# Score maxima taken over pairs of keys, masks by ScalarE, two heads masked by VectorE, out-degrees summed elsewhere

## The chip, the cores and the metric

The kernel runs on one core of one Trainium2 chip. The metric is the device time of one execution in microseconds (us).

## The reference, cut to what matters

There are 3125 nodes with 128 features and 100,000 edges (src, dst), dst sorted. Four layers follow each other, each with a residual and a layer norm:

```python
x = layernorm(x + relu(deg**-0.5 * segsum((x[src] + rel[type]) @ W, dst) + x @ loop_weight))   # first layer
Q, K, V = relu(x @ wq + bq), relu(x @ wk + bk), x @ wv            # 8 heads of 16 features
att   = sum(Q[row] * K[col], per head)     # row, col: the edges and one loop per node
alpha = softmax of att over the edges of each row, with its maximum subtracted
x = layernorm(x + segsum(V[col] * alpha, row) + bias)             # attention
x = layernorm(x + (segsum((x * out_deg**-0.5)[src], dst) @ W2) * in_deg**-0.5)
x = layernorm(x + two graph convolutions with loops)              # last layers
```

The change is about the maxima: for each node and head the largest score over the keys it has an edge to.

## The kernel before

The 3125 nodes are held as 25 blocks of 128 (`SB`), cut for some loops into seven chunks of 4, 4, 4, 4, 3, 3 and 3 blocks (`CHUNKS`, `FIRST`). `m.at` is the matrix of edge counts, 128 partitions by 25 blocks by 3200 columns in bf16. Scores and layers are matmuls against it. 3136 columns are used (`NP`).

The program has six stages with a barrier between them: `edge_tables`, `count_edges` (the matrix), `first_layer`, `score_maxima`, `attend` and `conv_chain` (the last two layers). PSUM has eight banks of 512 f32. Each engine has its own instruction stream, in order, and the streams meet through semaphores (`wait_ge`, `then_inc`).

`first_layer` (L748) works by rounds, one per chunk. In round c TensorE sums chunk c over 25 steps u of three matmuls (L1003) and puts in, at fixed steps, the tasks of chunk c-1 and the turning of blocks of the count matrix. VectorE follows the same steps: u = 0 adds the sums up (L1135, it waits for `summed`), u = 4 to 7 form the row and its statistics (L1143 to L1159), u = 10 normalises (L1164, after GpSimd's root), u = 16 and 17 split the queries into three bf16 parts (L1117 to L1122), u = 20 and 22 the keys. ScalarE copies x0 (u = 0) and x1 (u = 12) into `xt`, rectifies queries and keys out of PSUM (u = 14 and 17) and evacuates the turned counts. GpSimd adds the loops to the counts (L1085). SP stores: per chunk six DMAs of query parts, six of key parts, values and the turned counts, in a written order. The ring of turned counts has three rows.

`score_maxima` (L1185): for each block b of 128 query nodes, for each of two parts of the keys (`PARTS`, 1536 and 1600 columns) and each of eight heads, TensorE writes the scores into one half of PSUM (four banks) by matmuls over 96 rows (L1238), six products of bf16 parts. Then it adds -1e30 wherever there is no edge by matmuls of a scaled identity with a 0/1 mask (L1244). VectorE reduces the half to a maximum per node (L1276) and frees it for head n+2. ScalarE makes the mask of a part in two passes (L1256, which also sums the out-degrees of the part through its accumulator, and L1259). GpSimd does nothing in it. Keys are loaded once, one DMA per head (L1220), queries once per block (L1216).

`attend` recomputes scores for weights: ScalarE takes the exponential (L1493), VectorE multiplies by the counts (L1522), TensorE sums (L1429). The maxima enter through three extra rows of the queries. `conv_chain` (L528) runs 21 groups of 75 matmuls (L610), with the small dense matmuls in between (L589).

Of the kernel before, what the change touches and what calls it, by code (L numbers as in the profile page):

```python
# [100 lines left out]
def edge_tables(nc, m, src, dst, typ, ends_d, t):  # L101

    with ExitStack() as ctx:
# [173 lines left out]
        def _(pe):  # L279
# [16 lines left out]
            nc.tensor.transpose(m.bank[7][0:1, 0:QP], worst[:, 0:1], m.ident[0:QP, 0:QP]).then_inc(ends_turned, 1)  # L296


def count_edges(nc, m, t):
# [4 lines left out]
    with ExitStack() as ctx:  # L304
# [223 lines left out]
def conv_chain(nc, m, x2, w2, w3a, b3a, w3b, b3b, out):  # L528
# [3 lines left out]
    with ExitStack() as ctx:  # L532
# [48 lines left out]
        def _(pe):  # L581
# [11 lines left out]
            pe.wait_ge(w_loaded, 80)  # L593
            for i in range(3 * NCH):
# [145 lines left out]
PARTS = ((0, 1536), (1536, NP))  # L740
FAR = -1.0e30
# [6 lines left out]
def first_layer(nc, m, ad, types, rel, aggr_d, x0, weight, loop_weight, wq, bq, wk, bk, wv, x1, qs, ks, vd):  # L748
# [4 lines left out]
    with ExitStack() as ctx:  # L753
# [899 lines left out]
```

## Time and profile before

| | |
|---|---|
| median of 3 runs | 2389.84 us (2389.68 to 2390.51) |
| profiled execution | 2387.75 us, span 2386.0 us |
| TensorE busy | 2037.4 us, 85% |
| VectorE busy | 1936.1 us, 81% |
| ScalarE busy | 1196.2 us, 50% |
| GpSimd busy | 322.8 us, 14% |
| mean granted TensorE clock | 0.971 |

Durations below come from the one profiled execution, the comparison from runs. PE is TensorE's matmuls, PEld its weight loads, DVE is VectorE, ACT ScalarE, POOL GpSimd, and SPq the issue of DMAs by SP. A group of rows names line, engine, operation and tiles (written<-read), the number of instructions, their busy time and mean duration, then how long the engine was idle before them and what ended that. An arrow in square brackets in a timeline says the same of one instruction.

### The profile page before, as it was taken

How to read it: one execution, taken by the hardware profiler on the slowest of the kernel's cores; microseconds unless marked ns; L12 is line 12 of the kernel's file. 1: busy time of each engine (PE TensorE's matmuls, PEld its weight loads, DVE VectorE, ACT ScalarE, POOL GpSimd, SP SyncE). 2: the span in 40 equal slices, each digit the busy share in tenths (PEclk: the TensorE clock that was granted, in tenths of full speed). 3: DMA queues.
4: the chain of work that ended last, by engine and by line, in shares of the span. 5: the costliest groups of instructions: out<-in, count | busy, mean ns of one | idle time of the engine just before them, and what ended most of it. 6: DMA issues, size and time to landing. Idle time of an engine off the chain costs nothing. (4 is left out here: it accounts for less than half of the span.)

```text
span 2386.0 us, 37407 instructions
## 1 busy us (share of the span) xinstructions
PE 2037.4 (85%) x12628; PEld 893.0 (37%) x12770; DVE 1936.1 (81%) x1989; ACT 1196.2 (50%) x1655; POOL 322.8 (14%) x437
## 2 busy tenths in 40 slices
PE   4777779995888888888888988889888989699998
PEld 3555555672333333333332222222222222255545
DVE  7999983333999999999998999999999999443222
ACT  4988884664222222222214878778787878100000
POOL 3555541110000000000000020201111010410000
PEclk9999999997999999999998999999999999899999
DMA  0000003676000000000003444444444443100000
GB/s 21 0 0 0 0 15 111 222 247 202 7 7 7 11 7 7 7 7 7 10 4 101 115 114 122 107 117 114 111 121 113 120 111 98 37 1 1 1 10 19
DMA packets 266225, 145.17 MB, mean 61 GB/s; under 512 B 169668, under 2 KB 261082, under 8 KB 266099
## 3 DMA queue, kind: packets, MB, share of 16 engines
q1 hardware_dynamic: 265244, 143.02, 21.6%
q8 instruction: 85, 1.39, 0.3%
q10 hardware_dynamic: 854, 0.42, 0.1%
q14 instruction: 42, 0.34, 0.0%
HBM read 103.40 MB, written 39.97 MB: 60 GB/s over the span
## 5 line engine op out<-in xcount | busy, mean ns | idle before, releaser
L1276 DVE TENSOR_REDUCE max_mx<-ps 128x1 f32<-128x1536 f32 (+1 forms) x400 | 682.8, 1782 | 17.3 <-PE ps L1244 17.3
L1522 DVE SCALAR_TENSOR_TENSOR counts<-counts,att_a 128x1792 f32<-128x1792 f32 x263 | 533.1, 2074 | 26.1 <-ACT counts L1493 26.1
L1493 ACT ACTIVATE counts<-ps 128x896 f32<-128x896 f32 x526 | 454.1, 916 | 110.9 <-PE ps L1420 109.9
L1420 PE MATMUL ps<-att_q,att_k 99*128 99x448 bf16 x1400 | 336.4, 364 | 29.7 <-issue 25.0
L1256 ACT ACTIVATE max_mask<-counts 128x1536 bf16<-128x1536 bf16 (+1 forms) x50 | 75.5, 1509 | 513.2 <-PE ps L1244 501.6
L1244 PE MATMUL ps<-max_mask,max_far 128*128 128x512 bf16 (+1 forms) x1345 | 323.4, 352 | 3.2 <-issue 0.2
L1429 PE MATMUL ps<-counts,att_v 128*32 128x448 f32 x2104 | 256.4, 559 | 44.8 <-DVE counts L1522 15.6
L491 ACT ACTIVATE counts<-ps 128x899 f32 x261 | 246.7, 945 | 41.8 <-PE ps L438 41.0
L1420 PEld LDWEIGHTS ps<-att_q,att_k 99*128 99x128 bf16 x1400 | 109.9, 99 | 356.9 <-issue 169.7
L1238 PE MATMUL ps<-counts,max_q 96*128 96x512 bf16 (+1 forms) x700 | 169.1, 358 | 70.0 <-DVE max_mx L1276 41.9
L610 PE MATMUL ps<-counts 128*128 128x512 bf16 (+1 forms) x1036 | 205.5, 358 | 21.1 <-POOL counts L637 20.4
L1238 PE MATMUL ps<-max_keys,max_q 96*128 96x512 bf16 (+1 forms) x700 | 167.2, 355 | 39.8 <-DVE max_mx L1276 39.7
L409 POOL TENSOR_TENSOR counts<-counts,hot 128x29 bf16 x261 | 161.3, 618 | 181.7 <-ACT hot L494 172.3
L1522 DVE SCALAR_TENSOR_TENSOR att_e<-att_e,att_a 128x1792 f32<-128x1792 f32 x87 | 181.4, 2085 | 4.5 <-ACT att_e L1493 4.5
L1244 PEld LDWEIGHTS ps<-max_mask,max_far 128*128 128x128 bf16 x1400 | 123.0, 98 | 144.5 <-issue 2.7
L1493 ACT ACTIVATE att_e<-ps 128x896 f32<-128x896 f32 x174 | 150.2, 916 | 31.3 <-PE ps L1420 31.1
L436 PE MATMUL ps<-hot 128*128 128x108 bf16 (+1 forms) x523 | 126.6, 253 | 42.7 <-DVE hot L343 37.1
L629 ACT ACTIVATE ch_aggt<-ps 128x512 f32<-128x512 f32 (+1 forms) x21 | 11.6, 552 | 301.2 <-PE ps L610 301.2
L434 PE MATMUL ps<-hot 128*128 128x192 bf16 (+1 forms) x474 | 137.7, 309 | 24.4 <-ACT hot L494 21.9
L610 PEld LDWEIGHTS ps<-counts 128*128 128x128 bf16 x1050 | 103.1, 98 | 119.1 <-DMA ch_bias<-in_L_gnn_b 20.3
L711 DVE TENSOR_TENSOR counts<-ps,loop_norm_s 128x512 f32<-128x512 f32 (+1 forms) x14 | 8.9, 634 | 142.2 <-PE ps L589 142.2
L1238 PEld LDWEIGHTS ps<-counts,max_q 96*128 96x128 bf16 x700 | 53.0, 98 | 185.5 <-DVE max_mx L1276 109.1
(210 smaller groups left out, 2386.1 us busy)
## 6 DMA issues: line engine op xcount, KB each, us to landing
att_k<-keys SPq DMA_DIRECT2D x175, 198.0 KB
att_v<-values SPq DMA_DIRECT2D x175, 128.0 KB
counts_turned<-counts SPq DMA_DIRECT2D x25, 784.0 KB, 4.8
att_a<-counts_turned SPq DMA_DIRECT2D x175, 112.0 KB
max_q<-queries SPq DMA_DIRECT2D x25, 192.0 KB, 3.0
att_q<-queries SPq DMA_DIRECT2D x24, 173.2 KB
queries<-fl_cuts SPq DMA_DIRECT2D x24, 128.0 KB
keys<-fl_cuts SPq DMA_DIRECT2D x24, 128.0 KB
```

The lines of the kernel that those rows point to most:

```text
L409: pool.tensor_tensor(column, column, shared[k % NSH], op=ALU.add).then_inc(added, 1)
L434: nc.tensor.matmul(win[:, 0:SA, ds(at, n)], row(h, u, 0), cols[:, 0:SA, :], start=z == 0, stop=z == G - 1)
L436: nc.tensor.matmul(win[:, SA:SB, ds(at, n)], row(h, u, 0), cols[:, SA:SB, :], start=z == 0, stop=False)
L491: nc.scalar.activation(m.counts[:, :, ds(base[k % LOADED] + 1, WG - 1)], group_window(k % 4)[:, :, 1:WG], ACT.Copy).then_inc(evac, 1)
L610: last = nc.tensor.matmul(bank_agg[i % 2][:, 0:n], pieces[k % 2][:, q, b, :], m.at[:, b, at:at + n], start=b + q == 0, stop=q == 2 and b = ...
L1238: nc.tensor.matmul(halves[n % 2][:, col - lo:col - lo + w], q[b % 2][:, h, :], kk[h][:, col:col + w], start=True, stop=False)
L1244: last = nc.tensor.matmul(halves[n % 2][:, col - lo:col - lo + w], far[:, :], mask[(NPT * b + part) % NM][:, col - lo:col - lo + w], start ...
L1276: v.tensor_reduce(mx[b % 2][:, h, part:part + 1], halves[n % 2][:, 0:hi - lo], axis=AX.X, op=ALU.max)\
L1420: last = nc.tensor.matmul(m.bank[2 * (n % NS) + z][:, 0:CW], k[i][:, 2 * h + z, :], q[:, 2 * h + z, :], start=True, stop=True)
L1429: last = nc.tensor.matmul(m.bank[2 * NS + d % 2][VW * z:VW * (z + 1), 0:CW], vv[d // 2 % DG][:, head, :], quad[(2 * SB * c + d) % NQ][:, z ...
L1493: nc.scalar.activation(e[n % NE][:, :, :], m.ps[:, 2 * (n % NS):2 * (n % NS) + 2, 0:CW], ACT.Exp).then_inc(exped, 1)
L1522: v.scalar_tensor_tensor(w, w, 1.0, a[i % DG][:, :].unsqueeze(1).to_broadcast([P, 4, CW]), op0=ALU.min, op1=ALU.mult).then_inc(weighed, 1)
```

## The change

Keys are taken in pairs. A chunk of 512 keys is two halves of 256 (384: 192, the last 320: 160), so 3136 keys are 1568 pairs, in parts of 768 and 800. For the two keys of a pair, after a mask `far` has been subtracted from each score (0 where there is an edge, a bound `limit` above every score where not), max(low, high) = high + relu(low - high).

Six heads are paired. TensorE forms the difference in `lows` from the keys' difference (`kd`, formed, split into bf16 parts and stored by the first layer) and subtracts the masks' difference; it forms `highs` as before with its mask. ScalarE rectifies `lows` into SBUF (`rise`), VectorE adds `highs` and takes the maximum in one fused `tensor_tensor_reduce`. The other two heads are lone: no mask matmuls, and VectorE subtracts the mask and takes the maximum, once for each half. ScalarE makes two masks per round from the counts, relu(limit - limit * count). GpSimd subtracts them in place (far_a becomes the difference), after the lone heads have read far_a. The bound `limit` comes from maxima of queries and keys that VectorE takes in the first layer. Out-degrees are summed by VectorE from `m.at`, 22 blocks in the first layer and three in the maxima. The maxima may be off by rounding, so the attention's cap on the weights goes from 1.0 to 1e30. The semaphores of `edge_tables` are kept past their stage and freed by `count_edges`. In `conv_chain` TensorE's wait for the weights and biases moves.

```diff
 # count_edges
+        nc.clear_and_free_semaphores(t.sems)
 # conv_chain, TensorE
-            pe.wait_ge(w_loaded, 80)
...
                     if b == EARLY and i:
+                        if i == 1:
+                            pe.wait_ge(w_loaded, 80)
                         rows(i - 1)
 # constants
-PARTS = ((0, 1536), (1536, NP))
+PAIR_W = (256, 256, 256, 256, 192, 192, 160)
+PARTS = ((0, PAIR_AT[3]), (PAIR_AT[3], PAIRS))
+PAIRED = 6
+ALONE_AFTER = (1, 3)
 # first_layer
+        gap = xt[0:PR, 0:2 * D]
+        gap_cuts = qk[1][0:PR, 0:3 * D].bitcast(BF16).rearrange("p (k n) -> p k n", k=3)
+        DEGREES_AT = (1, 11, 13, 18)
+        def store_gaps(eng, p):
+            eng.wait_ge(gap_cut, p + 1)
+            for g in range(NX):
+                eng.dma_start(kd[g * HD:(g + 1) * HD, :, PAIR_AT[p]:PAIR_AT[p + 1]].rearrange("r h n -> h r n"),
+                             gap_cuts[:, K_PIECES[g], 0:PAIR_W[p]]).then_inc(gap_stored, 16)
 # SP, per chunk
-                store_cuts(p, 1, ks, K_PIECES, k_cut, k_stored)
+                if p + 1 < NCH:
+                    store_cuts(sp, p, 1, ks, K_PIECES, k_cut, k_stored)
                 for i in range(lo + 2, hi):
                     store_turned(i)
+                if p + 1 < NCH:
+                    store_gaps(sp, p)
 # ScalarE, u == 0, u == 17, and after the last chunk
+                            act.wait_ge(gap_cut, p)
...
+                            act.wait_ge(gap_stored, 16 * NX * p)
...
+            store_cuts(act, NCH - 1, 1, ks, K_PIECES, k_cut, k_stored)
+            store_gaps(act, NCH - 1)
 # VectorE
+                    elif u in DEGREES_AT and p < NCH - 1 and lo + DEGREES_AT.index(u) < hi:
+                        i = lo + DEGREES_AT.index(u)
+                        v.wait_ge(looped, i + 1)
+                        v.tensor_reduce(m.out_norm[:, i:i + 1], m.at[:, i, 0:NP], axis=AX.X, op=ALU.add)
                     elif u == 16:
+                        v.tensor_reduce(tops[:, 0, p:p + 1], qk[0][:, 0:n], axis=AX.X, op=ALU.max).then_inc(topped_by_chunk, 1)
                     elif u == 20:
+                        v.tensor_reduce(tops[:, 1, p:p + 1], qk[1][:, 0:n], axis=AX.X, op=ALU.max).then_inc(topped_by_chunk, 1)
+                        v.wait_ge(v_made, p + 1)
+                        v.tensor_tensor(gap[:, 0:w2], qk[1][0:PR, 0:w2], qk[1][0:PR, w2:2 * w2], op=ALU.subtract)
+                    elif u == 23:
+                        v.wait_ge(k_cut, p + 1)
+                        split_gap(PAIR_W[p])     # four operations on 96 partitions
```

`score_maxima` is new in most of its lines. Rounds r are (block, part); the order of heads is (0, 6), (0, 7), then for each round h0, h1, the lone head 6 of round r+1, h2, h3, the lone head 7 of round r+1, h4, h5. Entry n uses `lows[n % 2]` and `highs[n % 2]`, two banks each.

```diff
 # SP: queries of block 0, keys of part 0 (lone heads first), queries of block 1, keys of part 1
+            for c0, c1 in key_pieces(part):          # ((0, 3),) and ((3, 4), (4, 6), (6, 7))
+                eng.dma_start(kk[h][:, z, ...], src).then_inc(loaded, 16)      # per half z
+                eng.dma_start(kk[h][:, 0, lo:hi], kd[0:KS, h, lo:hi]).then_inc(loaded, 16)   # paired: z = 0
 # TensorE, entry n = (r, h)
+                if n >= 2:
+                    if order[n - 2][1] < PAIRED:
+                        pe.wait_ge(risen, pairs_to[n - 1])
+                    else:
+                        pe.wait_ge(half_maxed, alones_to[n - 1])
+                (matmuls of q with kk[h][:, 0] into lows)
+                if pair:
+                    pe.wait_ge(far_gap_made, r + 1)
+                    (matmuls of minus with far_a into lows)
+                last.then_inc(half_scored, 1)
+                if n >= 2:
+                    pe.wait_ge(maxed, n - 1)
+                (matmuls of q with kk[h][:, 1], for pairs of minus with far_b, into highs)
+                last.then_inc(scored, 1)
 # ScalarE
+                    act.wait_ge(half_scored, n + 1)
+                    if k >= 2:
+                        act.wait_ge(maxed, pair_at[k - 2] + 1)
+                    nc.scalar.activation(rise(k, w), shaped(k, lows[n % 2][:, 0:w]), ACT.Relu).then_inc(risen, 1)
+                    if h == 0 and r + 1 < NR:
+                        make(r + 1, 0, far_a[(r + 1) % 2], far_a_made)
+                    if h == 1 and r + 1 < NR:
+                        make(r + 1, 1, far_b[(r + 1) % 2], far_b_made)
 # make, one pass per piece of the part
+                    last = nc.scalar.activation(o, a, ACT.Relu, bias=m.limit[:, :], scale=m.minus_limit[:, :])
 # GpSimd
+                pool.wait_ge(half_maxed, len(alone) * (r + 1))
+                pool.tensor_tensor(far_a[r % 2][:, 0:w], far_a[r % 2][:, 0:w], far_b[r % 2][:, 0:w], op=ALU.subtract)\
+                    .then_inc(far_gap_made, 1)
+            pool.wait_ge(maxed, NALL)
+            pool.memset(m.at[:, :, NP:ND], 0.0)
 # VectorE: paired (after risen and scored), lone (low half, then high half)
+                    v.tensor_tensor_reduce(out=rise(k, w), in0=shaped(k, high), in1=rise(k, w), scale=1.0, scalar=0.0,
+                                           op0=ALU.add, op1=ALU.max, accum_out=to).then_inc(maxed, 1)
+                    v.tensor_tensor_reduce(out=low, in0=low, in1=far_a[r % 2][:, 0:w], ..., op0=ALU.subtract,
+                                           op1=ALU.max, accum_out=...).then_inc(half_maxed, 1)
+                    v.tensor_tensor_reduce(out=high, in0=high, in1=far_b[r % 2][:, 0:w], ..., op0=ALU.subtract,
+                                           op1=ALU.max, accum_out=to).then_inc(maxed, 1)
+                if part == 0 and b and h == 1:
+                    gather(b - 1)
+                    if b % 4 == 0 and FIRST[NCH - 1] + b // 4 - 1 < SB:
+                        i = FIRST[NCH - 1] + b // 4 - 1
+                        v.tensor_reduce(m.out_norm[:, i:i + 1], m.at[:, i, 0:NP], axis=AX.X, op=ALU.add)
```

## Rows read from the trace of the kernel before

**Rows 1.** Windows over part of the first layer and of the maxima, columns first.
```profile
core 0: us, PE busy (x) PEld busy (x) DVE busy (x) ACT busy (x) POOL busy (x), PEclk, DMA share, GB/s
377.00:570.00 193.00, 175.05 (x1367) 114.86 (x1378) 63.72 (x168) 113.86 (x217) 26.58 (x41) 0.96 0.60 206
592.00:1270.00 678.00, 590.19 (x2721) 224.66 (x2773) 677.18 (x420) 150.67 (x141) 0.00 (x0) 1.00 0.03 7
```

**Rows 2.** Groups by shape, window 592 to 1270: busy us, mean ns | idle, releaser.
```profile
L1276 DVE TENSOR_REDUCE max_mx<-ps 128x1 f32<-128x1600 f32 x199 | 346.9, 1816 | 0.0
L1276 DVE TENSOR_REDUCE max_mx<-ps 128x1 f32<-128x1536 f32 x197 | 330.1, 1748 | 0.0
L1259 ACT ACTIVATE max_mask<-counts,max_one 128x1600 bf16<-128x1600 bf16 x24 | 39.1, 1628 | 0.8
L1259 ACT ACTIVATE max_mask<-counts,max_one 128x1536 bf16<-128x1536 bf16 x23 | 36.2, 1575 | 0.7
L1256 ACT ACTIVATION_READ_ACCUMULATOR max_mask<-counts 128x1 f32 x47 | 8.8, 186 | 0.0
```

**Rows 3.** Waits, window 592 to 1270: us in total, times, longest.
```profile
PEld ps L1238 <- DVE max_mx L1276: 226.7, 370, 0.9
```

**Rows 4.** Groups: window 380 to 570, then the page.
```profile
L1143 DVE TENSOR_TENSOR fl_y<-ps,in_norm_s 128x512 f32<-128x512 f32 x4 | 2.8, 692 | 17.8 <-PE ps L945 17.8
...
L1493 ACT ACTIVATE counts<-ps 128x896 f32<-128x896 f32 x526 | 454.1, 916 | 110.9 <-PE ps L1420 109.9
...
L1522 DVE SCALAR_TENSOR_TENSOR counts<-counts,att_a 128x1792 f32<-128x1792 f32 x263 | 533.1, 2074 | 26.1 <-ACT counts L1493 26.1
```

**Rows 5.** GpSimd lines by source: duration ns min/median/max.
```profile
L1085 POOL TENSOR_TENSOR counts<-counts,identb x25: 420/426/430, 393.6 to 542.4; 128x128 bf16<-128x128 bf16 x25
...
L1406 POOL TENSOR_TENSOR att_acc<-att_acc,counts x7: 1262/1274/1275, 1392.5 to 2035.4; 112x512 f32<-112x512 f32 x7
...
L1408 POOL TENSOR_TENSOR att_acc<-att_acc,att_mv x7: 1043/1982/1983, 1404.2 to 2039.3; 112x512 f32<-112x512 f32 x7
```

**Rows 6.** Chain that ended last: start us, us, what.
```profile
2076.89 10.74 PE ps L610 x49
2139.21 12.19 PE ps L610 x75
```

**Rows 7.** Timeline of DVE, one round of the first layer and the last.
```profile
393.59 0.69 DVE L1135 TENSOR_TENSOR fl_aggt<-counts,ps 128x512 f32<-128x512 f32 x1 [3.97 <-PE ps L1003]
398.85 0.69 DVE L1143 TENSOR_TENSOR fl_y<-ps,in_norm_s 128x512 f32<-128x512 f32 x1 [4.57 <-PE ps L945]
403.73 1.11 DVE L1164 TENSOR_SCALAR fl_y<-fl_y,counts 128x128 f32<-128x128 f32 x4 [1.41 <-POOL counts L1089]
410.28 0.43 DVE L1117 CAST fl_cuts<-fl_qk 128x512 bf16<-128x512 f32 x1 [5.44 <-ACT fl_qk L1059]
414.47 0.43 DVE L1117 CAST fl_cuts<-fl_qk 128x512 bf16<-128x512 f32 x1 [1.85 <-ACT fl_qk L1071]
421.18 0.69 DVE L1135 TENSOR_TENSOR fl_aggt<-counts,ps 128x512 f32<-128x512 f32 x1 [4.36 <-PE ps L1003]
...
541.59 0.56 DVE L1135 TENSOR_TENSOR fl_aggt<-counts,ps 128x384 f32<-128x384 f32 x1 [1.81 <-PE ps L1003]
```

**Rows 8.** Timeline at the start and the end of the maxima.
```profile
568.61 0.65 SPq L1216 DMA_DIRECT2D max_q<-queries  x1
569.31 2.26 SPq L1220 DMA_DIRECT2D counts<-keys  x4
574.93 1.44 PE L1238 MATMUL ps<-counts,max_q 96*128 96x512 bf16 x3 [18.01 <-DMA counts<-keys]
...
1271.93 0.17 DVE L1279 TENSOR_REDUCE maxima<-max_mx 128x8 f32<-128x16 f32 x1
```

**Rows 9.** Timeline at the start of the last layers.
```profile
2050.67 0.91 DVE L678 TENSOR_TENSOR counts<-counts 128x512 bf16<-128x512 f32 x1
2054.11 0.13 PEld L610 LDWEIGHTS ps<-counts 128*128 128x128 bf16 x2 [20.29 <-DMA ch_bias<-in_L_gnn_b]
```

More of the change, by code:

```diff
@@ L739 @@
 NS = 3
-PARTS = ((0, 1536), (1536, NP))
-FAR = -1.0e30
+PAIR_W = (256, 256, 256, 256, 192, 192, 160)
+PAIR_AT = tuple(sum(PAIR_W[:c]) for c in range(len(PAIR_W) + 1))
+PAIRS = PAIR_AT[-1]
+PARTS = ((0, PAIR_AT[3]), (PAIR_AT[3], PAIRS))
+PAIRED = 6
+FINITE = 1.0e30
+ALONE_AFTER = (1, 3)
 AHEAD = 13
@@ L903, in _ @@
             sp.wait_ge(k_stored, 16 * NX * NCH)
+            sp.wait_ge(gap_stored, 16 * NX * NCH)
             sp.wait_ge(v_stored, 16 * NCH)
@@ L1207, in score_maxima @@
-        block = c2.enter_context(nc.Block())
-        per = NPT * HH
-        halves = [m.ps[:, 4 * i:4 * i + 4, :].rearrange("p k n -> p (k n)") for i in range(2)]
+        more = sb2("keys", [KS, HH // 2, 2, PAIRS], BF16)
+        spare = m.spare[0:KS, 0:HH * PAIRS].rearrange("p (h z n) -> p h z n", z=2, n=PAIRS)
+        kk = [spare[:, h] for h in range(HH // 2)] + [more[:, h] for h in range(HH // 2)]
+        tail = m.spare[:, HH * PAIRS:HH * PAIRS + 2 * P]
+        minus = tail[:, 0:P]
+        mx = [tail[:, P + 64 * i:P + 64 * i + 64].bitcast(F32).rearrange("p (h k) -> p h k", h=HH) for i in range(2)]
@@ new lines, in score_maxima @@
+        q = [sb2(f"q{i}", [KS, HH, P], BF16) for i in range(2)]
+        far_b = [sb2(f"far_b{i}", [P, PW], BF16) for i in range(2)]
+        far_a = [sb2(f"far_a{i}", [P, PW], BF16) for i in range(2)]
+        rise_a = sb2("rise", [P, PW], F32)
+        pads = m.at[:, :, NP:ND].bitcast(F32)
+        sem = lambda name: c2.enter_context(nc.semaphore("max_" + name))
+        half_scored, scored, risen, half_maxed, maxed = (sem(n) for n in "half_scored scored risen half_maxed maxed".split())
+        far_a_made, far_b_made, far_gap_made, ready = (sem(n) for n in "far_a_made far_b_made far_gap_made ready".split())
@@ L1280, in _, with gather @@
-            v.wait_ge(counted, NPT * SB)
-            v.tensor_tensor(m.out_norm[:, :], degree[0][:, :], degree[1][:, :], op=ALU.add)
+            v.tensor_single_scalar(minus, m.identb[:, :], -1.0, op=ALU.mult).then_inc(ready, 1)
+            for i in range(2):
+                v.memset(mx[i][:, :, :], 0.0).then_inc(ready, 1)
+            v.wait_ge(ready, 3)
+            def gather(b):
+                v.wait_ge(maxed, last_of[NPT * b + NPT - 1] + 1)
+                v.tensor_reduce(mall[:, b, :], mx[b % 2][:, :, :], axis=AX.X, op=ALU.max)
@@ L1284, in attend @@
+            gather(SB - 1)
 def attend(nc, m, mall, x1, qs, ks, vd, ad, bias, out):
```

281 lines of the change are left out of this document (190 added, 91 removed).

## The prediction

> **What bounds the kernel now.** I read the windows first. In the window of the maxima VectorE is busy 677 of 678 us, while TensorE, at a granted clock of 1.00, is busy 590 and ScalarE 151; in the first layer it is the other way round, TensorE 175 of 193 and VectorE 64 [rows 1]. The groups by shape say what VectorE does there: one reduce over 1536 or 1600 scores per head and part, 1748 and 1816 ns [rows 2], 400 of them in all. The view of waits confirms the direction: the weight loads of L1238 stand still for 226.7 us until a reduce has freed its half of PSUM [rows 3]. So the maxima run at VectorE's pace. They last from the first query load at 568.6 to 1272.1, 703.5 us [rows 8]. One round (one block, one part, eight heads) takes 8 x 1.782 less some overlap: 13.9 us.
>
> **The new round, step by step.** A part is now 768 or 800 pairs, 784 on average.
>
> TensorE: a paired head costs 4 x 784 columns, a lone one 2 x 784, together 28 x 784 = 21,950 a round. Unblocked, 49 matmuls of 512 columns take 10.74 us and 75 of 384 take 12.19 [rows 6], 0.43 ns per column; a set of 784 is 0.34 us, a paired head 1.36, the round 9.4 us. Small matmuls add little by these two rows.
>
> VectorE: ten fused passes (`tensor_tensor_reduce`), one per pair and two per lone head. No row shows this operation. From the reduce, with its slope of 68 ns per 64 elements, 784 elements are 0.95 us; from the addition that reads PSUM (512 in 692 ns) 0.98 [rows 2, 4]. I take 0.96. Lower bound 0.88, if neighbours overlap as the reduces do (199 of them keep VectorE busy for 346.9 us, 1743 ns each where one lasts 1816 [rows 2]); upper bound 1.14, if the result is read out by a second instruction like ScalarE's 186 ns [rows 2]. Ten are 9.6 us, and a result per block and its gather (0.17 [rows 8]) add 0.1.
>
> ScalarE: six rectifications of 784 from PSUM; 896 take 916 ns [rows 4], so 0.81. Two masks: by L1259, 1536 in 1575 and 1600 in 1628 [rows 2], a pass is 0.83 ns per element and about 0.30 us fixed. Part 0 needs one pass, 0.93 us; part 1 three pieces, 1.4 to 1.55 us. Mean 1.2. In sum 7.2 us, so ScalarE has room, but it works in order.
>
> GpSimd: far_a minus far_b once per round, 784 elements. From 128 in 426 ns to 512 in 1262 ns [rows 5] is 2.2 ns per element, so 1.86 us. Lower bound 1.5 (slope of the 1043 ns case); upper bound 3.9 to 4, because the same subtraction of L1408 takes 1982 instead of 1043 when VectorE's attention passes run beside it.
>
> None of the four sums reaches 10 us. But a chain runs through all of them. GpSimd may start only when the low pass of the round's second lone head has read far_a; TensorE may not finish h0 before GpSimd is done. From the moment G at which the gap is ready: matmuls over far_a 0.34 and about 0.2 until they are seen; rectify h0, ending at 1.36; then ScalarE has the next mask in front of h1 (1.2, so 2.55) and rectifies h1, 3.35. VectorE takes h1 at 3.4, having idled since h0. Behind it stand six passes in a row, h1, lone low, lone high, h2, h3, lone low: 6 x 0.96 = 5.8, to 9.2. TensorE keeps up here only just: the high half of h3 waits for the lone high pass and needs 0.9 of the 0.96 that h2 covers. Then GpSimd, 0.1 + 1.86 + 0.05: 11.2. Beside it TensorE must run h5 after the lone high pass (0.96 + 0.1 + 0.68 + 0.34 = 2.1), so a faster GpSimd would gain nothing. With the gather: 11.3 us a round, against 13.9.
>
> **Start and end of the maxima.** Keys now come in pieces: 54 issues instead of 9. The first load of keys landed some 5 us after its issue, and an issue takes 2.26/4 = 0.57 us [rows 8]. The lone heads' part 0 is in at 8 us (6.3 before: 574.9 less 568.6), the first G follows three fused passes and GpSimd at 13.8. The lone head of round 1 waits for the 42nd issue; at 0.57 us, or about 0.45 for the smaller pieces, these take 20.6 us, plus 5 to land: 25.6, where it would be wanted at 16.2. Stall 9.4. Three out-degree reduces of 3136 stay here, in front of the lone low pass: a reduce is 68/64 ns per element and 0.15 fixed, 3.4 us each, 10.2. The last round has no lone heads, 9.2 us; gather and GpSimd's clearing of the padding 2. Sum 13.8 + 9.4 + 49 x 11.3 + 9.2 + 10.2 + 2 = 598. Gain 105 us.
>
> **First layer.** VectorE is busy 10.0 us in a round of 27.6 (the five idle stretches of that round sum to 17.6) [rows 7]. Added are four out-degree reduces of 3.4 us, two maxima of 512 (0.7 each), the pair difference (0.4) and its split (1.5): 17 us. The reduce is priced at one element per cycle as L1276 shows for f32 [rows 2]; a row for bf16 is missing, so the lower bound is half of it. 10.0 + 17.0 + the 1.4 wait for GpSimd's root = 28.4, above 27.6. ScalarE's copy of x0 now waits for the split, whose source lies in xt; behind it on ScalarE queue the evacuations that TensorE's transposes wait for, so the round follows VectorE. So four rounds of 28.4 (the first 29.5) and two of three blocks of about 22.2: 159.5 from 393.6, against 148.0 before, when the last round began at 541.6 [rows 7]. That is +11.5. In the last chunk the added key work (2.5 us) is balanced by ScalarE's own queue taking twelve stores off SP: 0. Lower bound 0 (reduces at half the price, all under TensorE), upper +20, if SP's six more stores per chunk hold up the ring of turned counts.
>
> **The rest.** The moved wait: TensorE now starts when the first piece is there, 2051.6, instead of 2054.1 for the last bias [rows 9]. From there it is the chain, so -2.4 us; later pieces arrive in time. `FINITE` costs nothing, it is another constant. Freeing semaphores: 0, bound +1.
>
> **Sum.** +11.5 - 105 - 2.4 = -96 on the profiled execution's 2387.75, which is 2.1 below the median of 2389.84: 2292, or **2294 us** on the scale of the runs.
>
> **Two rules of the skill.** The addition of L1135 and GpSimd's L1085 start together in each round, one of the addition's inputs being in PSUM, and L1085 never exceeds 430 ns [rows 5, 7]; beside the attention passes, with both inputs in SBUF, L1408 takes 1982 instead of 1043. The Trainium skill (SBUF — State Buffer, "SBUF: two separate sides") says that a VectorE instruction locks GpSimd out for its whole length if it has two SBUF inputs or a two-port mode; by that rule, the trace agrees, and the new passes, with one input in PSUM, leave GpSimd at 1.86.
>
> **Rivals.** (1) As summed, 2294, chance 0.50; its own range is 2250 to 2330, from a pass of 0.88 to about 1.0 and a first layer of 0 to +20. (2) The chain is looser than I drew it, VectorE's ten passes pace the round at 9.7 us: 49 x 1.6 = 80 less, 2214. For it: every engine's sum is below 10. Against: h1 behind the mask is program order. Chance 0.12. (3) The fused pass needs its read-out, 1.14 us: seven passes in the critical round, +1.2, 60 us, 2354. For it: ScalarE's accumulating pass does just that. Chance 0.20. (4) GpSimd is slowed by the fused passes as L1408 is by the attention's: 3.9 us adds 2.0 per round, +100, 2394, slower. It decides from 3.8 us on. Against it stands L1085. Chance 0.06; between 2.5 and 3.8, counted in (3)'s stretch of time, 0.04. (5) The fused pass runs at half rate: 2 x 0.82 + 0.14 = 1.78, ten of them 17.8 a round, 2294 + 49 x 6.5 = 2612; it decides from about 1.23 us. The attention pass, two SBUF inputs without an accumulator, covers 1792 elements in 2074 ns [rows 4], no half rate, which speaks neither way for one with. Chance 0.05. The Trainium skill (Vector Engine (DVE) Microarchitecture Reference, "Points that are easy to get wrong") has the rule for (5): two non-bf16 SBUF sources with the accumulator halve the throughput. Here one source is PSUM; no row here shows it. (6) Gains eaten in the first layer and the key loads beyond my bounds: 0.03, about 2390.
>
> **How the numbers follow.** 0.2% is 4.8 us, about what a measurement can tell. Faster: (1), (2), (3) and the slow GpSimd below 3.8, 0.86, and half of (6): 0.87. Slower: (4), (5) and a part of (6), 0.11. Same: 0.02. The range leaves out (4) and (5) and the tail beyond (2): 2215 to 2370.
>
> **What would show it.** Fused passes of 0.95 us, not 1.1 or 1.8; rounds of 11.3 us; GpSimd near 1.9 in each; VectorE busy about 85% of the maxima with its idle before h1 and h0; a stall at the second round's lone head for a key load; VectorE without idle time in the first layer's rounds of 28.4; the last layers starting 2.4 us sooner. The forecast is wrong if the pass has a price of its own, if GpSimd is locked out, or if the stores of the first layer jam.

## Result and the profile after

The changed kernel takes 2293.97 us (median of 4 runs, 2291.06 to 2295.33) beside 2389.76 for the kernel before (4 runs): ratio 0.9599, 95% interval 0.9582 to 0.9615. It is faster, and the forecast was 2294 us. The profiled execution took 2294.91 us, so the stages below add up to its span. One execution of `mask_ahead` (6346 us) and one of the kernel before (2904 us, at a granted clock of 0.644) lie far from all the others, and the ratios and medians below leave them out. From the page of the kernel after, its span and busy times:

```profile
span 2293.2 us, 39801 instructions
PE 1988.8 (87%) x12771; PEld 921.8 (40%) x12772; DVE 1824.2 (80%) x2668; ACT 1396.5 (61%) x2005; POOL 539.7 (24%) x488
```

I cut both spans at the same events: VectorE's first sum of the first layer, the same of its last round, and the first DMA of the maxima, of the attention and of the last layers.

| stretch, us | before | after | difference | predicted |
|---|---|---|---|---|
| start to the first sum | 393.6 | 398.1 | +4.5 | 0 |
| six rounds of the first layer | 148.0 | 156.9 | +8.9 | +11.5 |
| its last chunk and the barrier | 27.0 | 32.6 | +5.6 | 0 |
| maxima | 703.9 | 597.2 | -106.7 | -105 |
| attention | 772.0 | 768.5 | -3.5 | 0 |
| last layers | 341.5 | 339.8 | -1.7 | -2.4 |
| sum | 2386.0 | 2293.2 | -92.8 | -96 |

How much of the first row is the change stays open, as the executions differ there too: in ten further executions of kernels whose work up to there is the changed kernel's the first sum stands between 395.2 and 398.3, and in a second one with the work of before at 396.2 (393.6 in the first). The attention took 766.1 to 772.1 us in those ten, 772.0 and 773.1 in the two of before. The other rows are taken up one by one below.

Windows over the rounds of the first layer and over the maxima, as in [rows 1]:

```profile
core 0: us, PE busy (x) PEld busy (x) DVE busy (x) ACT busy (x) POOL busy (x), PEclk, DMA share, GB/s
398.00:555.00 157.00, 149.46 (x1212) 98.92 (x1210) 144.38 (x202) 96.20 (x184) 19.68 (x37) 1.00 0.61 210
612.00:1150.00 538.00, 489.14 (x2608) 231.54 (x2606) 448.44 (x957) 332.99 (x463) 77.36 (x47) 0.98 0.04 10
```

In the maxima VectorE was never idle before; now it is busy 83% and TensorE 91%, so no engine's sum paces the round alone. In the first layer VectorE went from a third to 92%. The groups by shape between 640 and 1140 (busy us, mean ns | idle before, releaser), which answer to [rows 2, 5]:

```profile
L1469 DVE CUSTOM_DVE_ANT_1 counts<-ps,counts 128x768 f32<-128x768 f32 x65 | 62.2, 958 | 38.5 <-ACT counts L1431 26.6 <-PE ps L1401 11.9
L1469 DVE CUSTOM_DVE_ANT_0 max_rise<-ps,max_rise 128x768 f32<-128x768 f32 x64 | 61.1, 955 | 9.9 <-ACT max_rise L1431 8.4 <-PE ps L1401 1.5
L1474 DVE CUSTOM_DVE_ANT_0 ps<-ps,max_far_a 128x768 f32<-128x768 f32 x44 | 42.3, 961 | 0.0
L1431 ACT ACTIVATE max_rise<-ps 128x768 f32<-128x768 f32 x64 | 51.6, 806 | 52.0 <-PE ps L1391 52.0
L1444 POOL TENSOR_TENSOR max_far_a<-max_far_a,max_far_b 128x768 bf16<-128x768 bf16 x22 | 36.1, 1642 | 204.6 <-DVE counts L1474 204.6
```

A fused pass over 768 pairs is one instruction of 0.96 us, and GpSimd's subtraction 1.64. The idle time of VectorE sits in front of L1469 alone, and its releaser is mostly ScalarE. One round in the timeline of VectorE, ScalarE and GpSimd, with the first of TensorE's matmuls over the gap for h0 (665.62), shows why:

```profile
662.56 0.99 DVE L1474 CUSTOM_DVE_ANT_0 ps<-ps,max_far_a 128x800 f32<-128x800 f32 x1
663.47 0.14 DVE L1474 DVE_READ_ACCUMULATOR2_ANT counts<- 128x1 f32 x1
663.47 1.03 DVE L1479 CUSTOM_DVE_ANT_0 ps<-ps,max_far_b 128x800 f32<-128x800 f32 x1
663.78 1.71 POOL L1444 TENSOR_TENSOR max_far_a<-max_far_a,max_far_b 128x800 bf16<-128x800 bf16 x1 [9.85 <-DVE counts L1474]
...
665.62 0.50 PE L1391 MATMUL ps<-max_far_a,counts 128*128 128x512 bf16 x2
...
666.16 0.84 ACT L1431 ACTIVATE max_rise<-ps 128x800 f32<-128x800 f32 x1 [0.82 <-PE ps L1391]
666.89 1.02 ACT L1419 ACTIVATE max_far_a<-counts,out_norm 128x768 bf16<-128x768 bf16 x1
667.02 0.99 DVE L1469 CUSTOM_DVE_ANT_0 max_rise<-ps,max_rise 128x800 f32<-128x800 f32 x1 [0.47 <-ACT max_rise L1431]
667.81 0.83 ACT L1431 ACTIVATE counts<-ps 128x800 f32<-128x800 f32 x1
...
668.67 0.99 DVE L1469 CUSTOM_DVE_ANT_1 counts<-ps,counts 128x800 f32<-128x800 f32 x1 [0.64 <-ACT counts L1431]
...
674.68 1.64 POOL L1444 TENSOR_TENSOR max_far_a<-max_far_a,max_far_b 128x768 bf16<-128x768 bf16 x1 [9.19 <-DVE counts L1474]
```

Here the chain of the prediction can be read off. The low pass of the second lone head (662.56) releases GpSimd at 663.78, which is done at 665.49; TensorE adds the gap to h0 at 665.62; ScalarE rectifies h0 at 666.16, makes the next mask at 666.89 and only then rectifies h1 at 667.81, so VectorE idles 0.64 us in front of 668.67 (1.22 where the mask has three pieces). GpSimd starts again 10.90 us later, and 11.49 after that: a round is 11.2 us on average, 11.3 were predicted. The instruction that reads the accumulator (663.47, 0.14 us) is there, but the next pass starts at the same 663.47: passes follow each other every 0.91 to 0.95 us.

### The profile page after: what moved, and what is told of

It reads as the page before. It is cut to its first block and busy times, and to the rows that moved or that the text cites. A ratio compares the mean times of both kernels' runs of the same rounds, so it can differ in the third digit from the quotient of the medians.

```text
span 2293.2 us, 39801 instructions
## 1 busy us (share of the span) xinstructions
PE 1988.8 (87%) x12771; PEld 921.8 (40%) x12772; DVE 1824.2 (80%) x2668; ACT 1396.5 (61%) x2005; POOL 539.7 (24%) x488
## 5 line engine op out<-in xcount | busy, mean ns | idle before, releaser
L499 ACT ACTIVATE counts<-ps 128x899 f32 x261 | 246.8, 946 | 43.4 <-PE ps L446 32.7
L442 PE MATMUL ps<-hot 128*128 128x192 bf16 (+1 forms) x523 | 161.8, 327 | 56.4 <-ACT hot L502 47.3
L1444 POOL TENSOR_TENSOR max_far_a<-max_far_a,max_far_b 128x768 bf16<-128x768 bf16 (+1 forms) x50 | 83.6, 1671 | 527.3 <-DVE counts L1474 527.3
L1431 ACT ACTIVATE max_rise<-ps 128x768 f32<-128x768 f32 (+1 forms) x150 | 123.3, 822 | 132.4 <-PE ps L1391 131.6
L1469 DVE CUSTOM_DVE_ANT_1 counts<-ps,counts 128x768 f32<-128x768 f32 (+1 forms) x150 | 146.2, 975 | 72.4 <-ACT counts L1431 47.2
L1431 ACT ACTIVATE counts<-ps 128x768 f32<-128x768 f32 (+1 forms) x150 | 122.9, 819 | 102.2 <-PE ps L1391 57.1
L1469 DVE CUSTOM_DVE_ANT_0 max_rise<-ps,max_rise 128x768 f32<-128x768 f32 (+1 forms) x150 | 145.7, 972 | 27.7 <-ACT max_rise L1431 21.8
L1607 POOL TENSOR_TENSOR counts<-counts 112x512 f32<-112x512 f32 x7 | 145.2, 20746 | 72.2 <-DMA counts<-state 72.2
L1391 PE MATMUL ps<-max_far_a,counts 128*128 128x512 bf16 x600 | 152.2, 335 | 2.3 <-POOL max_far_a L1444 2.3
L1401 PE MATMUL ps<-max_far_b,counts 128*128 128x512 bf16 x600 | 151.1, 333 | 0.0
```

The source lines that it names most:

```text
L442: nc.tensor.matmul(win[:, 0:SA, ds(at, n)], row(h, u, 0), cols[:, 0:SA, :], start=z == 0, stop=z == G - 1)
L499: nc.scalar.activation(m.counts[:, :, ds(base[k % LOADED] + 1, WG - 1)], group_window(k % 4)[:, :, 1:WG], ACT.Copy).then_inc(evac, 1)
L1391: last = nc.tensor.matmul(lows[n % 2][:, c:c + k], minus, far_a[r % 2][:, c:c + k], start=False, stop=True)
L1401: last = nc.tensor.matmul(highs[n % 2][:, c:c + k], minus, far_b[r % 2][:, c:c + k], start=False, stop=True)
L1431: nc.scalar.activation(rise(k, w), shaped(k, lows[n % 2][:, 0:w]), ACT.Relu).then_inc(risen, 1)
L1469: v.tensor_tensor_reduce(out=rise(k, w), in0=shaped(k, high), in1=rise(k, w), scale=1.0, scalar=0.0, op0=ALU.add, op1=ALU.max, accum_out=t ...
```

## Experiments

All are timed against the kernel before on the same chip; medians of 3 to 11 runs unless said otherwise.

**1 and 2. Is GpSimd in the chain, and without slack?** `pool_twice` lengthens its work, `pool_half` halves it (half of the subtraction is left out).

```diff
 # pool_twice
+for z, op in enumerate((ALU.add, ALU.subtract)):
+    pool.tensor_tensor(far_a[r % 2][:, 0:w // 2], far_a[r % 2][:, 0:w // 2], far_b[r % 2][:, 0:w // 2], op=op)     # each waits for the one before
 # pool_half
-pool.tensor_tensor(far_a[r % 2][:, 0:w], far_a[r % 2][:, 0:w], far_b[r % 2][:, 0:w], op=ALU.subtract)
+pool.tensor_tensor(far_a[r % 2][:, 0:w // 2], far_a[r % 2][:, 0:w // 2], far_b[r % 2][:, 0:w // 2], op=ALU.subtract)
```

> GpSimd adds far_b to half of far_a and takes it off again before its subtraction; nothing else differs and the values stay. My account of the round (GpSimd's subtraction lies in the chain, with next to no slack behind it): its work per round goes from 1.7 to about 3.6 us, and 48 rounds grow by 1.6 to 1.9 us each: 2370 us, between 2355 and 2385. Rival (GpSimd idles 9 of 11 us, so its length is hidden): within 10 us of 2294. A second rival, that GpSimd's longer work slows VectorE's passes, would show in passes longer than 0.96 us.

> GpSimd subtracts only the first half of far_b; the other half of the gap's mask is left out, so the maxima are not the reference's. By the prediction (TensorE must run h5 behind the lone high pass, so a faster GpSimd gains nothing): GpSimd takes about 0.9 instead of 1.7 us and the round stays at 11.2 us: 2290 to 2294 us. Rival (GpSimd alone holds the head of the round): 0.8 us less in each of 49 rounds, 2255 us.

Measured: 2409.65 us (ratio 1.0086, 1.0068 to 1.0104), above the band expected, and 2293.14 us (0.9592, 0.9575 to 0.9609). GpSimd in the timeline of `pool_twice`, then the windows of two of its rounds, from one start of GpSimd to the next; last, `pool_half`:

```profile
667.86 1.96 POOL L1445 TENSOR_TENSOR max_far_a<-max_far_a,max_far_b 128x400 bf16<-128x400 bf16 x2 [9.74 <-DVE counts L1478]
669.90 1.69 POOL L1448 TENSOR_TENSOR max_far_a<-max_far_a,max_far_b 128x800 bf16<-128x800 bf16 x1
```

```profile
667.86:680.72 12.86, 10.54 (x57) 4.81 (x56) 9.38 (x21) 6.71 (x8) 3.58 (x4) 1.00 0.00 0
680.72:694.78 14.06, 11.80 (x57) 5.45 (x56) 9.46 (x22) 7.88 (x12) 3.45 (x3) 0.88 0.06 15
```

```profile
661.33 0.94 POOL L1444 TENSOR_TENSOR max_far_a<-max_far_a,max_far_b 128x400 bf16<-128x400 bf16 x1 [10.58 <-DVE counts L1474]
...
663.17 0.50 PE L1391 MATMUL ps<-max_far_a,counts 128*128 128x512 bf16 x2
```

```profile
L1444 POOL TENSOR_TENSOR max_far_a<-max_far_a,max_far_b 128x384 bf16<-128x384 bf16 x22 | 20.1, 912 | 221.4 <-DVE counts L1474 221.4
```

GpSimd's work grew by 2.0 us, two rounds take 26.92 instead of 22.39, so each grew by 2.3. The windows show the two parts of it. The first round, at a granted clock of 1.00, takes 12.86 instead of 10.90 us: 1.96 more, about what GpSimd's work grew by. The second, at 0.88, takes 14.06 instead of 11.49, and other rounds of its kind that have 1.00 take 13.35; so the rest is TensorE's clock, 0.7 us here. (The profiled execution, 2401 us, is the fastest of the four.)

At half the work the round stays where it was (597.3 and 597.2 us for the maxima). GpSimd ends 0.7 us sooner, but TensorE's matmul over the gap starts 1.84 us after GpSimd's start in both kernels (663.17 less 661.33, 665.62 less 663.78): until then TensorE is busy with h5, as predicted. In the changed kernel GpSimd is thus done 0.1 us before TensorE gets there. It has next to no slack, and a faster GpSimd gains nothing. The passes keep their 955 to 1032 ns in all three.

**3. Is the mask between h0 and h1 what VectorE waits for?**

```diff
+if h == 0 and r + 1 < NR:                       # ahead of the wait for h0
+    make(r + 1, 0, far_a[(r + 1) % 2], far_a_made)
 act.wait_ge(half_scored, n + 1)
...
-if h == 0 and r + 1 < NR:
-    make(r + 1, 0, far_a[(r + 1) % 2], far_a_made)
```

> The next round's far_a mask is made in front of h0's rectification, while ScalarE waits for GpSimd and TensorE, instead of between the rectifications of h0 and h1. My account (program order on ScalarE makes the 0.6 to 1.2 us idle time of VectorE before h1): that idle time goes, h0 comes some tenths later, and the round falls by about 0.5 us to 10.7: 2270 us, between 2260 and 2280. Rival (TensorE, busy 91% of the time, or GpSimd is what paces the round): the idle time only moves to another place, 2290 to 2300 us.

Measured: 2274.82 us (three runs), ratio 0.9520 (0.9500 to 0.9541). The two groups of L1469 with 768 elements:

```profile
L1469 DVE CUSTOM_DVE_ANT_0 max_rise<-ps,max_rise 128x768 f32<-128x768 f32 x66 | 63.0, 955 | 29.0 <-ACT max_rise L1433 27.6 <-PE ps L1401 1.5
L1469 DVE CUSTOM_DVE_ANT_1 counts<-ps,counts 128x768 f32<-128x768 f32 x66 | 63.1, 956 | 13.2 <-PE ps L1401 11.9 <-ACT counts L1433 1.3
```

ScalarE's share of the idle time before odd passes (h1 among them) fell from 26.6 to 1.3 us; before even ones (h0) it rose from 8.4 to 27.6, as h0's rectification now stands behind the mask. The balance is 0.4 us a round (10.82 after 11.20), and the maxima take 578.4 instead of 597.2 us. So program order on ScalarE was worth 19 us.

**4. What do the out-degree sums cost, and where?**

```diff
-    elif u in DEGREES_AT and p < NCH - 1 and lo + DEGREES_AT.index(u) < hi: ...
-    if b % 4 == 0 and FIRST[NCH - 1] + b // 4 - 1 < SB: ...
+v.memset(m.out_norm[:, :], 1.0)
```

> All out-degree sums (22 in the first layer, 3 in the maxima) are left out, and 1.0 stands for every out-degree. My account (in the first layer the sums make VectorE the pace; in the maxima each holds the chain for 4.3 us): 9 less in the first layer, 13 less in the maxima: 2272 us, between 2266 and 2278. Rival (the first layer is longer because of the key gaps and their stores, not because of the sums): only the 13 of the maxima, 2281 us.

Measured: 2270.48 us, ratio 0.9500 (0.9483 to 0.9517). The six rounds of the first layer fell from 156.9 to 149.1 us, the maxima from 597.2 to 581.5. So of the +8.9 in the first layer 7.8 are the sums; 1.1 is left for everything else that was added there, the key gaps and the maxima of queries and keys. The first round of the kernel after shows a sum there, the last row one in the maxima:

```profile
398.73 3.41 DVE L1216 TENSOR_REDUCE out_norm<-counts 128x1 f32<-128x3136 bf16 x1
...
703.43 3.41 DVE L1485 TENSOR_REDUCE out_norm<-counts 128x1 f32<-128x3136 bf16 x1
```

3136 elements in bf16 take 3.41 us, and the sum in the maxima holds GpSimd's next start back by 4.3 us (15.79 instead of 11.49 from 697.07). Without the sums GpSimd's starts of rounds 1 and 49 lie 538.2 us apart instead of 552.9: 4.9 us for each of three, where 3.4 were forecast. (Another 1.2 us is a shorter wait for keys in round 1, which the sums don't touch.) Windows of the kernel after, over the round with the first of these sums, over a part of it, and over the round behind it:

```profile
697.00:713.00 16.00, 11.75 (x55) 5.62 (x56) 13.01 (x23) 7.10 (x13) 1.79 (x2) 0.79 0.05 12
707.00:712.00 5.00, 4.14 (x13) 1.90 (x14) 3.83 (x9) 0.81 (x1) 0.00 (x0) 0.50 0.00 0
713.00:724.00 11.00, 10.59 (x60) 5.15 (x58) 9.42 (x21) 7.29 (x9) 1.62 (x2) 1.00 0.01 1
```

TensorE stands still for 3.6 us behind the sum, until 707.86. Its granted clock is then 0.50, the lower of its two levels (1.2 GHz), up to 712, and 1.00 in the next round; the 0.79 is the mean over both. Two of its matmuls take 0.8 us there instead of 0.5, which fits that a sum of 3.4 us holds the chain for 4.3. Behind the three sums the following rounds are longer by 0.2, 1.3 and 1.1 us in all.

**5. The tail of the first layer.** In the kernel after, the stores of the last chunk:

```profile
572.11 9.02 ACTq L844 DMA_DIRECT2D keys<-fl_cuts  x6
...
581.17 4.47 ACTq L850 DMA_DIRECT2D key_gaps<-fl_qk  x6
587.62 0.63 SPq L1351 DMA_DIRECT2D max_q<-queries  x1
```

The same stores by line and queue, over the whole first layer (ns of one, shortest/median/longest):

```profile
L844 SPq DMA_DIRECT2D keys<-fl_cuts x36: 603/603/847, 425.5 to 558.6; - x36
L844 ACTq DMA_DIRECT2D keys<-fl_cuts x6: 625/1516/2265, 572.1 to 580.1; - x6
L850 SPq DMA_DIRECT2D key_gaps<-fl_qk x36: 696/732/1747, 430.4 to 564.3; - x36
L850 ACTq DMA_DIRECT2D key_gaps<-fl_qk x6: 706/708/767, 581.2 to 584.9; - x6
```

```diff
-if p + 1 < NCH:
-    store_cuts(sp, p, 1, ks, K_PIECES, k_cut, k_stored)
+store_cuts(sp, p, 1, ks, K_PIECES, k_cut, k_stored)
 # ScalarE
-store_cuts(act, NCH - 1, 1, ks, K_PIECES, k_cut, k_stored)
 store_gaps(act, NCH - 1)
```

> The six key stores of the last chunk go back to SP; ScalarE's queue keeps only the six stores of the key gaps. My account of the first layer's longer tail (each key store takes 1.5 us to issue on ScalarE's queue, 9.0 us for six, where SP needs 4.1 for six): both groups are issued side by side by about 578 instead of 585.6 us, the maxima begin 5 to 7 us sooner: 2288 us, between 2285 and 2290. Rival (the stores' transfers or SP's other stores set the end of the layer): 2294 us.

Measured: 2288.78 us, ratio 0.9579 (0.9566 to 0.9592). The same stores, side by side:

```profile
573.01 5.25 ACTq L850 DMA_DIRECT2D key_gaps<-fl_qk  x6
573.37 4.36 SPq L844 DMA_DIRECT2D keys<-fl_cuts  x6
```

The tail is 29.1 instead of 32.6 us. It differs between executions: 30.4 to 32.7 us in the eight that issue the last key stores on ScalarE's queue, 28.9 to 29.1 in the three that issue them on SP, 25.5 and 27.0 in two of the work of before. So about half of the +5.6 comes from where the key stores are issued (3.5 in this pair). The rest is not shown apart; the gap's own work and stores lie there. The intervals of the two kernels overlap, so it is the timeline that shows this gain and its place, not the ratio.

Why the six key stores are slow is open. It is no fixed price of ScalarE's queue: the shortest of them took 0.63 us there, about as on SP (0.60), and the six gap stores behind them took 0.71 each, where SP takes 0.73.

**6. The start of the maxima.** The lone head of round 1 waits for a semaphore that also counts the loads of h0 to h2.

```diff
-NKG = 5
+NKG = 6
-return (3 if h < 3 or h >= PAIRED else 4) if part else ...
+return (3 if h >= PAIRED else 5 if h < 3 else 4) if part else ...
```

> Part 1 of the lone heads' keys gets a semaphore of its own, so the lone head of round 1 waits for the 30th load and not for the 42nd, which is the last of h0 to h2. My account (the 7 us stall at the start of the maxima is the time of twelve issues of 0.45 us): 5 us less there; h0 of round 1 may wait a little: 2289 us, between 2287 and 2291. Rival (the loads' own transfers set it): 2294 us.

Measured: 2283.23 us, ratio 0.9556 (0.9543 to 0.9569), below the band expected. The wait, in the kernel after and then in this one:

```profile
610.19 0.85 PE L1386 MATMUL ps<-max_keys,max_q 96*128 96x512 bf16 x2 [6.86 <-DMA counts<-keys]
```

```profile
604.53 0.51 PE L1386 MATMUL ps<-max_keys,max_q 96*128 96x512 bf16 x2 [0.95 <-DMA max_keys<-keys]
```

The idle time of TensorE fell from 6.86 to 0.95 us. The maxima became 9.5 us shorter (587.7), more than the wait: in the window from 590 to 619 the mean granted clock rose from 0.60 to 0.78, and GpSimd's second start came 9.0 us sooner (12.7 instead of 21.7 us behind its first).

**7. The moved wait of the last layers, alone in the kernel before.**

```diff
-pe.wait_ge(w_loaded, 80)
 for i in range(3 * NCH):
...
+                        if i == 1:
+                            pe.wait_ge(w_loaded, 80)
```

> The kernel before with one part of the change: the last layers' wait for five weight loads stands behind the first matmuls. My account: TensorE starts 1.6 to 2.4 us sooner after the first issue of these layers: 2388 us, ratio 0.9992. Rival (what follows waits for the weights all the same): no difference, 2389.8 us.

Measured: 2386.47 us (11 runs) beside 2388.11 (15 runs): ratio 0.9986 (0.9977 to 0.9995). TensorE's first matmuls there, and in the kernel after:

```profile
2053.91 2.29 PE L611 MATMUL ps<-counts 128*128 128x512 bf16 x5 [17.64 <-DVE counts L679]
```

```profile
1961.31 2.29 PE L619 MATMUL ps<-counts 128*128 128x512 bf16 x5 [18.43 <-DVE counts L687]
```

From the first DMA of the stage (2046.74 and 1953.36) it is 7.2 and 7.9 us, against 9.6 to the first weight load before (2054.11 less 2044.55), and the releaser is now the first piece from VectorE instead of the load of the biases. By the timeline the gain is 2.4 us here (1.6 by the medians), 1.6 in the kernel after, where the first load of x landed 0.7 later than in the kernel before.

**8. The sources of the fused pass and GpSimd.** A measurement behind the last round.

```diff
+for phase in range(3):
+    v.sem_inc(phased, 1)                                 # GpSimd: four subtractions of 768 bf16
+    for k in range(8):                                   # each waits for the one before
+        if phase == 2: last = v.tensor_tensor(two, one, one, op=ALU.subtract)
+        else: last = v.tensor_tensor_reduce(out=two, in0=one if phase else two, in1=one, ...)
+    ...                                                  # behind each phase both wait; GpSimd's four once more alone
```

`one` lies in SBUF, `two` in PSUM.

> A measurement behind the last round of the maxima; the kernel's own work is unchanged. Three phases of eight VectorE passes of 768 f32 elements with four GpSimd subtractions of 768 bf16 elements started beside each: (a) the fused pass with one source in PSUM and one in SBUF, (b) the fused pass with both sources in SBUF, (c) a plain subtraction with both sources in SBUF. The prediction's rivals: if two SBUF sources with an accumulator halve the rate, (b) takes 1.7 us where (a) takes 0.96 and (c) about 0.9; if only SBUF sources matter, (b) and (c) are alike. If two SBUF sources lock GpSimd out, its subtraction stays at 1.64 us in (a) and takes 2.5 us or more in (b) and (c); if the lock doesn't depend on the sources, it is the same in all three. The whole adds 20 to 35 us to the time, which isn't of interest.

Measured in one execution (2331.8 us). VectorE's passes of phases (a), (b) and (c), and then all of GpSimd's:

```profile
1182.64 0.97 DVE L1504 CUSTOM_DVE_ANT_0 ps<-ps,max_rise 128x768 f32<-128x768 f32 x1
...
1192.58 2.05 DVE L1504 CUSTOM_DVE_ANT_0 ps<-max_rise 128x768 f32<-128x768 f32 x1
1194.72 2.05 DVE L1504 CUSTOM_DVE_ANT_0 ps<-max_rise 128x768 f32<-128x768 f32 x1
1196.86 0.97 DVE L1504 CUSTOM_DVE_ANT_0 ps<-max_rise 128x768 f32<-128x768 f32 x1
...
1201.24 12.70 DVE L1502 TENSOR_TENSOR ps<-max_rise 128x768 f32<-128x768 f32 x8 [0.18 <-DVE counts L1504]
```

```profile
1180.71 6.11 POOL L1453 TENSOR_TENSOR max_far_a<-max_far_b 128x768 bf16<-128x768 bf16 x4
1188.06 7.88 POOL L1453 TENSOR_TENSOR max_far_a<-max_far_b 128x768 bf16<-128x768 bf16 x4 [1.24 <-DVEq L1498]
1201.23 7.88 POOL L1453 TENSOR_TENSOR max_far_a<-max_far_b 128x768 bf16<-128x768 bf16 x4 [5.28 <-DVEq L1498]
1214.10 6.10 POOL L1453 TENSOR_TENSOR max_far_a<-max_far_b 128x768 bf16<-128x768 bf16 x4 [4.99 <-DVEq L1509]
```

GpSimd alone (1214.10) takes 6.10 us for four. Beside passes with a source in PSUM it takes 6.11: nothing lost on either side. Beside passes with SBUF sources alone it takes 7.88, and it is VectorE that pays: its pass takes 2.05 us while GpSimd works and 0.97 from 1196.86 on, once GpSimd is done. Without an accumulator (1201.24) GpSimd's time is the same, and the eight passes take 12.70 us together, about as in (b). The half rate expected by one rival never shows: 768 elements with both sources in f32 SBUF take 0.97 us when GpSimd is quiet. Both sources were the same tile here, for VectorE and for GpSimd, and it is one execution; these are limits of this measurement.

**9 to 11. A version that beats both.** GpSimd idles 9 us of 11, so it can hold the out-degree sums.

```diff
+for z in range(18)[slice(0, 7) if r % 2 == 0 else slice(7, 18)]:     # behind the subtraction of round r
+    if z < 13: pool.tensor_tensor(fold, counts or fold, m.at[:, i, 224 * (z + 1):224 * (z + 2)], op=ALU.add)
+    else: pool.tensor_tensor(fold or sevens, fold[:, 0:k], fold[:, k:2 * k], op=ALU.add)     # 224 to 7
+v.tensor_reduce(m.out_norm[:, b0:b1], sevens[:, 0:b1 - b0, :], axis=AX.X, op=ALU.add)        # twice
```

> The out-degrees are no longer summed by VectorE: in the maxima GpSimd folds each block of 3136 counts to 7 by 18 additions of at most 224 elements, behind its subtraction, in its 9 us of idle time, and VectorE sums the rest in two reduces. My account: the first layer loses the 7.7 us and the maxima the 16 us that went with the sums left out altogether, less about 1 for the last reduces: 2271 us, between 2267 and 2276. Rival (GpSimd's additions slow VectorE's passes or run into the next subtraction): 0.5 us and more in each of 49 rounds, 2295 us or more.

> The changed kernel with the far_a mask made ahead, the key stores back on SP and the out-degrees folded by GpSimd. If the three causes are separate, their gains add up: 18.8 for the mask, 6 for the stores, 23 for the out-degrees: 2246 us, between 2240 and 2255. Rival (with the mask gone from the chain GpSimd's longer work or TensorE, 93% busy, becomes the pace): 2260 us.

> all_three with the split key semaphore as well. If the fourth cause is separate too: 5 less than the 2248.4 of all_three: 2244 us, between 2241 and 2247. Rival (with the faster start the stall moves to h0 or h3 of round 1): 2248 us.

Measured: `pool_degrees` 2269.31 us (0.9499, 0.9485 to 0.9514), `all_three` 2248.42 (0.9412, 0.9400 to 0.9425), `all_four` 2240.51 (0.9379, 0.9366 to 0.9392), the last 0.5 below its band. In `pool_degrees` VectorE's passes keep their 955 to 1032 ns, and the time is that of the version without any sums. The four causes mostly add up: 24.7 for the sums, 19.2 for the mask, 5.2 for the stores and 10.7 for the semaphore are 59.7 by medians, 53.5 were gained together. (The versions were timed in different sessions, between which the median of the kernel before moved from 2388.1 to 2390.2.) In `all_four` the window of the maxima, and a group of GpSimd's additions:

```profile
612.00:1110.00 498.00, 465.87 (x2525) 225.31 (x2570) 431.46 (x944) 334.45 (x459) 286.18 (x459) 1.00 0.04 10
```

```profile
L1451 POOL TENSOR_TENSOR max_fold<-max_fold,counts 128x224 bf16<-128x224 bf16 x275 | 167.0, 607 | 19.8
```

TensorE is now busy 94% at full clock, VectorE 87%, and GpSimd 57%, in the way of nobody: two rounds take 21.65 us, as with the mask alone.

## Why the prediction came out right, and where it missed

The mechanism of the maxima was right: a chain through the engines, none of which is busy all the time, paces the round. Its length (11.3 predicted, 11.20 measured) was built from rows of other operations, and its pieces hold. In the round shown, h1's fused pass starts 3.18 us after the gap is ready (3.4 predicted), and the six passes from it on span 5.78 (5.8). At the head of the round two paths run side by side, to which the prediction gave 2.0 us (GpSimd) and 2.1 (TensorE's h5). TensorE's is the one that ends last, 2.15 us after the lone high pass starts (665.62 less 663.47), and GpSimd's 0.1 sooner.

- The fused pass: 0.96 taken, 955 to 1032 ns measured, started every 0.91 to 0.95 us. Rival (3) is out: the read-out exists, 0.08 to 0.14 us, but hides behind the next pass. In the kernel before, ScalarE's read-out of 186 ns [rows 2] said nothing about VectorE's.
- GpSimd: 1.86 taken from the additions of 128 and 512 elements [rows 5], 1.67 measured; at 768 elements its slope is lower. That a faster GpSimd gains nothing was right (experiment 2), that it has next to no slack too (experiment 1, 1.96 us lost for 2.0 added at full clock).
- Rival (4), GpSimd slowed: excluded by 1.64 us in each round. Its price was too high by its own row: 1982 ns instead of 1043 is a factor of 1.9, which makes 3.5 us of 1.86, and not 3.9, so by the prediction's own limit of 3.8 the kernel would not have been slower than before. Experiment 8 shows when it happens: with two SBUF sources beside a busy GpSimd the passes follow each other every 2.14 us, GpSimd losing 0.44 us per subtraction and VectorE 1.08 per pass. The Trainium skill (SBUF — State Buffer, "SBUF: two separate sides") calls it an exclusive lock that whoever starts first holds for its whole instruction. The trace agrees that a source in PSUM removes it wholly; full exclusion would be 0.97 + 1.53 = 2.50 us per pair, so 2.14 shows some overlap left.
- Rival (5), half rate: excluded. Experiment 8 could not find it with two f32 SBUF sources either, at 0.97 us for 768. The Trainium skill (Vector Engine (DVE) Microarchitecture Reference, "Points that are easy to get wrong") states half the throughput for the form `S2S2D2_STT` with two non-bf16 SBUF sources. The pass measured here is another operation (CUSTOM_DVE_ANT_0 in the trace). For it the measurement decides, with one tile read twice: it is not halved. The first layer has a SCALAR_TENSOR_TENSOR with two f32 SBUF sources and no accumulator (L1198); its 512 elements take 0.69 us, as much as the addition before it with one source in PSUM (L1194, 0.69). Whether that operation is halved with an accumulator, no run here shows.
- Rival (2), rounds of 9.7 us: excluded at 11.2. `all_four` reaches 10.8, where TensorE is 94% busy.
- First layer: +11.5 forecast, +8.9 measured in the rounds. Rounds of four blocks take 27.9 us (29.26 the first), 28.4 forecast. The reduce was priced right (3.4, 3.41 measured), its share is 7.8 (experiment 4).
- The tail was the step most clearly missed: "In the last chunk the added key work (2.5 us) is balanced by ScalarE's own queue taking twelve stores off SP: 0". It is +5.6. I moved stores to another queue at the price of SP's issue. On ScalarE's queue the six key stores took 9.02 us where SP needs 4.1, the six gap stores stand behind them, and the layer ends with the last. Moving the key stores back gains about half of it (experiment 5); the other half, and why the key stores are slow there, stay open.
- Three out-degree sums in the maxima: 10.2 forecast, 14.7 measured. I counted the reduce and not what TensorE's clock loses behind the wait (0.50 for some 5 us, experiment 4).
- Start of the maxima: the gap was ready after 11.3 us instead of 13.8, and the stall at round 1's lone head was there, 6.9 us of TensorE instead of 9.4. Its cause was named, the 42nd issue; that a semaphore of its own would remove most of it, and 9.5 us with it, was not.
- The moved wait: -2.4 forecast, -2.4 alone by the timeline (-1.6 by the medians), -1.6 in the changed kernel.

That the sum hit within 3 us, and the median within 0.1, is partly luck, because the misses cancel: +5.6 (tail), +4.5 (start of the program), +4.5 (sums in the maxima) and +0.7 (moved wait) against -2.6 (rounds of the first layer), -3.5 (attention) and -6.2 in the rest of the maxima. What is open: how much of the program's start and of the attention belongs to the change at all. The starts of the changed work (395.2 to 398.3) overlap with the later of the two of before (396.2), and the longest attention of the changed work (772.1) with the shorter of before (772.0).

## What to carry to other kernels

When no engine's sum fills a round, follow one round's chain through the engines in program order; it gives the length, and it names the two or three instructions whose place matters. Where two paths end within 0.1 us of each other, lengthening one costs in full and shortening it gains nothing, so try both. A mask made while its engine waits anyway, and a semaphore that counts only what its waiter needs, gained 19 and 10 us here for no work saved. A stall of TensorE of some us was paid twice here, once as time and once as clock. And stores that move to another queue don't keep the price of their old one: put a range on it, and count what stands behind them.

## What the runs showed of the hardware

- VectorE's fused pass with accumulator and one source in PSUM takes 0.955 us for 768 f32 elements, with its accumulator read overlapped.
- VectorE and GpSimd together on SBUF: 2.05 us for a pass with two SBUF sources that takes 0.97 alone, 1.97 for a subtraction that takes 1.53; with one source in PSUM both keep their times.
- A reduce of 3136 bf16 elements takes 3.41 us. By the two f32 reduces of [rows 2] (1.06 ns per element and 0.12 us fixed) it would be 3.45, so bf16 is no faster here.
- Six key stores of the same form took 6.6 to 9.1 us to issue on ScalarE's queue and 4.0 to 5.6 on SP, over the executions. Single ones ranged from 0.63 to 2.27 us on ScalarE's queue in the kernel after, and six gap stores took 4.5 to 6.4 there, 5.1 to 5.8 on SP.
- Behind a stall of 3.6 us TensorE's granted clock was 0.50 for some 5 us, while its matmuls ran; over that round of 16 us it is 0.79, where the neighbouring round has 1.00.
